# A displacement-attention and feed-forward layer: chunks of 2, 4, 4, 2, 2 and 2 token tiles instead of four of 4

**Trace summary.** One profiled execution on the slowest core, in us unless ns is written; L12 is line 12 of the kernel. 1 busy time (PEld: TensorE's weight loads), 2 busy tenths in 40 slices (PEclk: granted clock), 3 DMA queues, 4 the chain that ended last, 5 costly groups with the idle time before them and its releaser, 6 DMA issues.

```text
span 845.4 us, 12004 instructions; the slowest of 8 cores (835.4 to 845.4 us)
## 1 busy us (share of the span) xinstructions
PE 543.6 (64%) x3817; PEld 262.3 (31%) x3817; DVE 625.2 (74%) x826; ACT 656.0 (78%) x585; POOL 128.4 (15%) x127
## 2 busy tenths in 40 slices
PE   1865657224347565883664977658587787596966
PEld 1422123002113232431232423234243254343643
DVE  5485547566997878789997877998989887755551
ACT  0387789999999699999996999999989994310321
POOL 2412300000022100020131210003503002020112
PEclk9787878555669686896785999759889699698989
DMA  7866991100039415020176123304524600787011
GB/s 150 132 97 150 170 231 43 43 1 1 0 85 193 97 31 107 1 75 1 51 129 145 37 89 76 63 0 84 127 65 87 126 2 26 154 181 133 2 49 50
DMA packets 119376, 69.45 MB, mean 82 GB/s; under 512 B 101955, under 2 KB 103379, under 8 KB 119060
## 3 DMA queue, kind: packets, MB, share of 16 engines
q1 hardware_dynamic: 111940, 57.25, 29.2%
q0 software_dynamic: 7376, 11.44, 9.3%
HBM read 44.33 MB, written 19.01 MB: 75 GB/s over the span
## 4 chain that ended last, share of the span: by engine, by line
ACT 26%; PE 24%; DVE 20%; issue 14%; DMA 10%; SPq 3%; POOL 1%; DVEq 1%; ACTq 0%; POOLq 0%
ACT s_ring L861 13%; ACT s_ring L856 9%; DVE s_ring L660 8%; PE ps_q L1087 6%; PE ps_q L1068 6%; DMA VALbuf<-s_stage 5%; PE ps_q L1099 3%; PE ps_q L1112 3%; PE ps_x L1018 2%; DVE s_xk L745 2%; DVE s_mx L687 2%; DMA s_xt<-xs 2%; DVE s_bst L607 2%; SPq L556 2%; DMA s_bd<-BD 2%
## 5 line engine op out<-in xcount | busy, mean ns | idle before, releaser
L660 DVE TENSOR_TENSOR s_ring<-s_D 128x2048 bf16<-128x2048 bf16 x256 | 315.7, 1267 | 65.5 <-PE ps_x L1018 64.4
L861 ACT ACTIVATE s_ring<-s_ring,s_pcols 128x1024 bf16<-128x1024 bf16 x256 | 272.2, 1147 | 1.7 <-DVE s_ring L660 1.7
L856 ACT ACTIVATE s_ring<-s_ring,s_bdmgc 128x2048 bf16<-128x2048 bf16 x128 | 248.3, 1998 | 17.6 <-DVE s_ring L660 17.6
L1018 PE MATMUL ps_x<-s_ring,s_bd 128*32 128x512 bf16 x1024 | 100.4, 476 | 173.8 <-ACT s_ring L861 93.8
L497 POOL TENSOR_TENSOR s_rs<-s_ve,s_mhalf 128x1 f32<-128x1 f32 (+2 forms) x34 | 32.1, 945 | 442.5 <-DVE s_ve L612 442.5
L1018 PEld LDWEIGHTS ps_x<-s_ring,s_bd 128*32 128x32 bf16 x1024 | 19.3, 99 | 233.5 <-issue 233.2
L1087 PE MATMUL ps_q<-s_xk,s_wk 128*128 128x256 bf16 x512 | 72.9, 307 | 26.6 <-DVE s_xk L745 25.6
L1068 PE MATMUL ps_q<-s_wcp,s_stage 128*128 128x512 bf16 x256 | 74.2, 446 | 12.0 <-DVE s_stage L719 12.0
L485 POOL TENSOR_TENSOR s_x<-s_th,s_x 128x512 f32<-128x512 f32 x32 | 44.3, 1390 | 189.9 <-DVE s_th L763 189.8
L1087 PEld LDWEIGHTS ps_q<-s_xk,s_wk 128*128 128x128 bf16 x512 | 54.9, 110 | 47.6 <-issue 33.8
L1112 PE MATMUL ps_q<-s_wv,s_kact 128*128 128x512 bf16 x256 | 58.9, 379 | 5.4 <-ACT s_kact L897 4.1
(11 more groups left out here) (106 smaller groups left out, 686.8 us busy)
## 6 DMA issues: line engine op xcount, KB each, us to landing
s_x<-xs SPq DMA_DIRECT2D x19, 512.0 KB, 6.2
out<-s_x SPq DMA_DIRECT2D x16, 512.0 KB, 2.7
s_xt<-xs SPq DMA_DIRECT2D x13, 512.0 KB, 5.2
VALbuf<-s_stage SPq DMA_DIRECT2D x16, 256.0 KB, 4.1
s_v<-VALbuf SPq DMA_DIRECT2D x16, 256.0 KB, 3.7
Ebuf<-s_w SPq DMA_DIRECT2D x16, 256.0 KB, 4.0
s_wval<-W_val POOLq DMA_DIRECT2D x8, 256.0 KB, 9.9
s_wcp<-W_cproj POOLq DMA_DIRECT2D x8, 256.0 KB, 16.6
```

Of the source, the lines that this page charges most:

```text
L660: e.tensor_tensor(AP(s_ring[:, :].tensor, ring(G), [[NR * 2048, 128], [1024, 2], [512, 2], [1, 512]]), AP(d, 2 * pi * DW + 1 + j0, [[row, ...
L856: e.activation(out=at, in_=at, func=AF.Gelu, bias=s_bdmgc[:, 0:1]).then_inc(a_act, 1)
L861: k = e.activation(out=at, in_=at, func=AF.Gelu, bias=s_pcols[:, j:j + 1])
L1018: i = e.matmul(ps_x[32 * cg:32 * cg + 32, 512 * ht:512 * ht + 512], s_bd32[:, pi * 128 + v * 32:pi * 128 + v * 32 + 32], s_ring[:, at:at + ...
```

**Old kernel.**

| | us |
|---|---|
| median of 3 runs (lowest, highest) | 847.99 (845.46, 848.88) |
| the profiled execution, its time | 847.08 |
| its span, slowest core (all cores) | 845.4 (835.4 to 845.4) |
| first strain subtraction starts | 43.9 |
| last strain subtraction starts | 691.2 |
| last `gelu` ends, of 256 strain groups | 700.8 |
| ScalarE busy | 656.0 (78%) |
| VectorE busy | 625.2 (74%) |
| TensorE matmuls busy | 543.6 (64%) |

**Reference program.**

```python
def attention(x, ...):                     # x is layer-normed; 16 heads, 16 displacement dims, window 64
    disp = (x @ W_disp).reshape(B, T, nh, bd).transpose(0, 2, 1, 3)
    val  = (x @ W_val ).reshape(B, T, nh, hs).transpose(0, 2, 1, 3)
    strain = windows(disp, 64) - disp[:, :, :, None, :]          # [B, nh, T, 64, 16]
    bond   = gelu(strain @ W_strain + rel_emb @ W_pos) @ W_bond
    damage = sigmoid(gelu(strain @ W_dmg + b_dmg) @ W_dmg_out + b_dmg_out)
    weights = softmax(where(cmask, bond - 10.0 * damage, -inf), axis=-1)
    out = einsum('bntd,bntde->bnte', weights, windows(val, 64))
    return out.transpose(0, 2, 1, 3).reshape(B, T, C) @ W_cproj

def ffn(x, ...):                           # x_prev is x one token earlier
    xr = mu_r * x + (1.0 - mu_r) * x_prev
    xk = mu_k * x + (1.0 - mu_k) * x_prev
    return sigmoid(xr @ W_r.T) * (square(relu(xk @ W_k.T)) @ W_v.T)

x = x + attention(layernorm(x))
x = x + ffn(layernorm(x))
```

**Patch.** The tiles are cut into chunks of 2, 4, 4, 2, 2 and 2. In a chunk of two tiles a strain group of 2048 columns holds four window offsets of 256 columns (two kinds of 8 heads x 128 tokens x 2 tiles) instead of two of 512, so there are still 256 groups, 32 for a short chunk, and a bond `gelu` of a short chunk is four instructions of 512 columns. `lg` of a short chunk issues 16 matmuls of 256 columns instead of 8 of 512. `tanh`, `comb` and `sexp` come once per chunk (and offset block of 16) with a width that follows the chunk. The first `dsd0` projection covers 64 + 256 tokens in four steps instead of 64 + 512 in five. The order of all steps is made anew by the scheduler.

```diff
-NCH = 4
-NG = 64
+TILES = (2, 4, 4, 2, 2, 2)
+NCH = len(TILES)
+FIRST = [sum(TILES[:c]) for c in range(NCH)]
+BASE = [16 * t for t in FIRST] + [16 * NTILE]
+NGR = BASE[NCH]
...
+def group(G):
+    c = max(k for k in range(NCH) if BASE[k] <= G)
+    g, n = divmod(G - BASE[c], 4 * TILES[c])
+    half, q = divmod(n, 2 * TILES[c])
+    return c, g, 1 - half, q
...
-        add(("gelu", G), "act", 1.95 if G % 16 < 8 else 2.16, (("sub", G),), (), (), 0.0, 60.0)
+        add(("gelu", G), "act", 1.95 if pi else 2.16 if TILES[c] == 4 else 2.3, (("sub", G),), (), (), 0.0, 60.0)
...
-        if G % 16 == 7:
-            before = (("lg", m),) + ((("snorm", 4 * (c - 2) + 3),) if c >= 2 else ())
-            add(("tanh", c, G % NG // 16), "act", 1.15, before, (), (), 0.0, 0.0)
+        if q == 2 * TILES[c] - 1 and pi:
+            before = (("lg", m),) + ((("snorm", FIRST[c - 1] - 1),) if c >= 2 else ())
+            add(("tanh", c, g), "act", 0.28 * TILES[c], before, (), (), 0.0, 0.0)
...
-                    add(("dsd", c, hf, pi), "pe", 2.0, (("val", t, 1),) + ((("sub", NG * (c - 1) - 1),) if c > 1 else ()), ("Q",),
+                    add(("dsd", c, hf, pi), "pe", 2.0, (("val", t, 1),) + ((("sub", BASE[c - 1] - 1), ("xarg",)) if c > 1 else ()), ("Q",),
...
-            for k in range(5):
-                add(("dsd0", k), "pe", 2.2, tuple(("lnev", t) for t in range(-1, 4)) + (("wdsev", 6), ("wdsev", 7)), ("Q",), (), 0.0, 5.0)
+            for k in range(4):
+                add(("dsd0", k), "pe", 1.6, tuple(("lnev", t) for t in range(-1, TILES[0])) + (("wdsev", 6), ("wdsev", 7)), ("Q",), (), 0.0, 5.0)
...
-        add(("sexp", c), "act", 6.2, tuple(("smax", 4 * c + ts, 1) for ts in range(4)), (), (), 0.0, 9.0)
+        add(("sexp", c), "act", 2.6 + 0.9 * TILES[c], tuple(("smax", FIRST[c] + ts, 1) for ts in range(TILES[c])), (), (), 0.0, 9.0)
...
-                e.tensor_tensor(AP(s_ring[:, :].tensor, ring(G), [[NR * 2048, 128], [1024, 2], [512, 2], [1, 512]]),
-                                AP(d, 2 * pi * DW + 1 + j0, [[row, 128], [4, 2], [DW, 2], [1, 512]]),
-                                AP(d, 2 * pi * DW + 64, [[row, 128], [0, 2], [DW, 2], [1, 512]]),
+                e.tensor_tensor(AP(s_ring[:, :].tensor, ring(G), [[NR * 2048, 128], [2 * w, n], [w, 2], [1, w]]),
+                                AP(d, 2 * pi * DW + 1 + j0, [[row, 128], [4, n], [DW, 2], [1, w]]),
+                                AP(d, 2 * pi * DW + 64, [[row, 128], [0, n], [DW, 2], [1, w]]),
                                 ALU.subtract).then_inc(v_arg, 1)
...
-                    for i in range(2):
-                        j = 16 * g + 8 * (q % 2) + q // 2 + 4 * i
-                        at = s_ring[:, ring(G) + 1024 * i:ring(G) + 1024 * i + 1024]
+                    w = 256 * TILES[c]
+                    for i in range(2048 // w):
+                        j = offset(G, i)
+                        at = s_ring[:, ring(G) + w * i:ring(G) + w * i + w]
                         k = e.activation(out=at, in_=at, func=AF.Gelu, bias=s_pcols[:, j:j + 1])
...
-                for ht in range(2):
-                    for cg in range(4):
-                        at = ring(2 * m + cg // 2) + (cg % 2) * 1024 + ht * 512
-                        i = e.matmul(ps_x[32 * cg:32 * cg + 32, 512 * ht:512 * ht + 512],
-                                     s_bd32[:, pi * 128 + v * 32:pi * 128 + v * 32 + 32],
-                                     s_ring[:, at:at + 512], start=(v == 0), stop=(v == 3),
-                                     tile_position=(0, 32 * cg))
+                w = 128 * TILES[c]
+                for v in (q // 2,) if TILES[c] == 4 else (q, q + 1):
+                    for ht in range(2):
+                        first, last = (True, True) if TILES[c] == 4 else (ht == 0, ht == 1)
+                        for cg in range(4):
+                            at = ring(2 * m + cg // 2) + (cg % 2) * 1024 if TILES[c] == 4 else ring(2 * m + v - q) + cg * 512
+                            i = e.matmul(ps_x[32 * cg:32 * cg + 32, w * ht:w * ht + w],
+                                         s_bd32[:, pi * 128 + v * 32:pi * 128 + v * 32 + 32],
+                                         s_ring[:, at + ht * w:at + ht * w + w], start=(v == 0 and first), stop=(v == 3 and last),
+                                         tile_position=(0, 32 * cg))
```

More of the change, by code:

```diff
@@ L19 @@
 NTILE = 16
-NCH = 4
-NG = 64
+TILES = (2, 4, 4, 2, 2, 2)
[3 more added lines that the diff above has]
+NGR = BASE[NCH]
 NR = 6
+LW = 64 + 128 * TILES[0]
 DW = 64 + 512
@@ L29 @@
 AHEAD = 3
+CHUNK = [c for c in range(NCH) for _ in range(TILES[c])]
+def group(G):
[3 more added lines that the diff above has]
+    return c, g, 1 - half, q
 LANDING = {"ldx": 5.0, "vst": 3.0, "dump": 3.5, "read": 3.0, "ldv": 3.3, "ldx1": 3.0, "ldx2": 4.5, "out": 3.0}
@@ L52, in plan @@
         add(("wdtev", ht), "dve" if ht else "act", 0.9, (("wdt", ht),), (), (("wdt", ht),))
-    add(("pos",), "pe", 1.0, (("trl", 2),), ("Q", "Q"))
-    add(("posev",), "dve", 0.7, (("pos",), ("lns", 3)), (), (("pos",),))
+    add(("pos",), "pe", 1.0, (("trl", TILES[0] - 1),), ("Q", "Q"))
+    add(("posev",), "dve", 0.7, (("pos",), ("lns", TILES[0] - 1)), (), (("pos",),))
     for i in range(8):
@@ L57, in plan @@
         add(("wdsev", i), "dve" if i % 2 else "act", 0.7, (("wds", i),), (), (("wds", i),))
-    for G in range(NCH * NG):
-        c, m = G // NG, G // 2
+    for G in range(NGR):
+        (c, g, pi, q), m = group(G), G // 2
         before = (("gelu", G - NR),) if G >= NR else (("wds", 7), ("posev",))
-        if G % NG == 0:
-            before += tuple(("dsdev", c, hf, pi) for hf in (0, 1) for pi in (0, 1)) if c else tuple(("dsd0ev", k) for k in range(5))
+        if G == BASE[c]:
+            before += tuple(("dsdev", c, hf, k) for hf in range(TILES[c] // 2) for k in (0, 1)) if c else tuple(("dsd0ev", k) for k in range(4))
@@ L74, in plan @@
-        if G % 16 == 7:
-            before = (("lg", m),) + ((("snorm", 4 * (c - 2) + 3),) if c >= 2 else ())
-            add(("tanh", c, G % NG // 16), "act", 1.15, before, (), (), 0.0, 0.0)
-        elif G % 16 == 15:
-            add(("comb", c, G % NG // 16), "dve", 1.22, (("lg", m), ("tanh", c, G % NG // 16)), (), (), 0.0, 0.0)
+            if q == 1 and not pi:
+                before += (("tanh", c, g),)
+            elif q == 1 and (c, g) != (0, 0):
+                before += (("comb", c, g - 1) if g else ("comb", c - 1, 3),)
@@ L80, in plan @@
+            add(("lg", m), "pe", 0.8 if TILES[c] == 4 else 1.1, before, (), (f"ring{(G - 1) % NR}", f"ring{G % NR}"), 0.0, 0.0)
+        if q == 2 * TILES[c] - 1 and pi:
+            before = (("lg", m),) + ((("snorm", FIRST[c - 1] - 1),) if c >= 2 else ())
+            add(("tanh", c, g), "act", 0.28 * TILES[c], before, (), (), 0.0, 0.0)
+        elif q == 2 * TILES[c] - 1:
+            add(("comb", c, g), "dve", 0.3 * TILES[c], (("lg", m), ("tanh", c, g)), (), (), 0.0, 0.0)
     for c in range(NCH):
-        for ts in range(-1 if c == 0 else 0, 4):
-            t = 4 * c + ts
+        for ts in range(-1 if c == 0 else 0, TILES[c]):
+            t = FIRST[c] + ts
@@ L83, in plan @@
             k = (t + 2) % 2
-            if c == 0:
-                add(("ln", t), "dve", 1.8, (("lns", t - 2),) if t > 0 else (), (), (), 6 + 2 * (ts + 1), 10.0)
-            else:
-                add(("ldx", t), "sp", 0.1, (("lns", t - 1 if t > 4 else 0),) + ((("sub", NG * (c - 1) + 4),) if ts == 0 else ()))
-                add(("ln", t), "dve", 1.8, (("ldx", t), ("lns", t - 2)), (), (), 0.0, 10.0)
+            begun = (("sub", BASE[c - 1] + 4),) if c and ts == 0 else ()
+            if t >= 4:
+                add(("ldx", t), "sp", 0.1, (("lns", t - 1 if t > 4 else 0),) + begun)
+                add(("ln", t), "dve", 1.8, (("ldx", t), ("lns", t - 2)), (), (), 0.0, 10.0)
+            else:
+                add(("ln", t), "dve", 1.8, ((("lns", t - 2),) if t > 0 else ()) + begun, (), (), 6 + 2 * (t + 1), 10.0)
@@ L104, in plan @@
         if c == 0:
-            for k in range(5):
-                add(("dsd0", k), "pe", 2.2, tuple(("lnev", t) for t in range(-1, 4)) + (("wdsev", 6), ("wdsev", 7)), ("Q",), (), 0.0, 5.0)
+            for k in range(4):
+                add(("dsd0", k), "pe", 1.6, tuple(("lnev", t) for t in range(-1, TILES[0])) + (("wdsev", 6), ("wdsev", 7)), ("Q",), (), 0.0, 5.0)
                 add(("dsd0ev", k), "dve", 0.7, (("dsd0", k),), (), (("dsd0", k),), 0.0, 5.0)
     for c in range(NCH):
-        for ts in range(4):
-            t = 4 * c + ts
+        for ts in range(TILES[c]):
+            t = FIRST[c] + ts
             for ht in range(2):
@@ L114, in plan @@
                 add(("smax", t, ht), "dve", 2.3 if t == 0 else 1.46, (("str", t, ht),), (), (("str", t, ht),), 0.0, 9.0)
-        add(("sexp", c), "act", 6.2, tuple(("smax", 4 * c + ts, 1) for ts in range(4)), (), (), 0.0, 9.0)
-        for ts in range(4):
```

(101 more changed lines are left out.)

6 lines of the change are left out of this document (3 added, 3 removed).

**Outcome.** The kernel now needs 1.1% less time.

The changed kernel takes 838.88 us (median of 4, 837.79 to 841.37) against 848.43 us (median of 4, 845.46 to 852.2) for the kernel before: a ratio of 0.9889, 95% interval 0.9844 to 0.9935. It is faster by about 10 us (5 to 13 by the interval), where 36 us were forecast.

What follows compares the result with a forecast made beforehand. ScalarE was taken to limit the kernel until 701 us, then a softmax and feed-forward chain mostly on TensorE. Ring's end 701 + 15 + 10 + 5 - 7 = 724 us, with a tail of 90 near 814; predicted 812 us, range 788 to 834.

Steps and rivals of the forecast that it cites:

- the pair in the tail: Tail after the last Gelu: one of three feed-forward passes taken away, shortening it by about 45 us to some 100.
- the tail of 90: Tail length used in the sum: some 100 us with a pass gone, 80 if the backlog is smaller.
- the ring's end at 724: End of the ScalarE-limited ring: 701 + 15 + 10 + 5 - 7 = 724 us.
- Narrow Gelus: ScalarE in short chunks: 64 of 128 bond Gelus become four instructions of 512 columns, costing 6 to 32 us, likeliest 15.
- Work of the moved pair: ScalarE in the ring: the moved pair's evictions, four tanh of 0.59 us and some ten like them, about 10 us.
- Switches between Exp and Gelu: ScalarE in the ring: two more switches to Exp and back, perhaps 5 us.
- The start: Ring begins some 7 us earlier, since only two tiles and the halo must be normed first.
- waits at the handovers: Later chunks' first tanh waits for its logits buffer, 25 us at two boundaries; kernel about 870 us; slower overall given 0.08.

**Why the prediction was right in direction and too large by 27 us.**

**The main cause of the outcome.** The chunks of two take one pair of tiles out of the tail, which falls from 144.6 to 103.5 us, 41 us. For that the ring, which ScalarE limits, ends 35 us later, at 736.2 instead of 700.8 us. 41 less 35 is the 6 us between the two profiled spans; the medians differ by 10, and the profiled execution of the change was the slowest of its four (841.4 us). With the narrow Gelus of the short chunks made wide again (each with one offset's bias for two, everything else the same) the ratio to the kernel before fell from 0.9889 to 0.9725, and the ring ended at 720.1 us. So some 14 to 16 us of the 35 are the narrow Gelus (the intervals of the ratios leave about 5 us either way). The forecast was 812 us, its sum 814; of the 26 us from there to the profiled span of 839.7, the tail makes 13.5 and the ring's end 12.

**Right: the pair in the tail.** The prediction said that taking one feed-forward pass away would shorten the tail by about 45 us to some 100. It is 103.5, with passes at 759 and 810 us instead of 729, 782 and 815. The traces say where the 41 us are: from the ring's end to the last chunk's first pass it was 81.3 us and is 73.7, the 33.4 us from that pass to the last chunk's second are gone, and from the last pass to the end it is 29.9 and 29.8 us. With the last chunk short but four tiles before it (chunks of 2, 4, 4, 4 and 2), there were three passes again (736, 785, 823 us), two of them left over from the four; the tail was 134.9 us, and the kernel took 852.9 us against 851.0 for the one before: nothing gained.

**Wrong: the tail of 90.** The sum did not use the 100 but 90, for a smaller backlog, that is, less left over from the chunk before. This failed by 13.5 us: one pair is left over as before (its pass at 759 us, where it was 729). The logits of this last but one pair are complete at 648.2 us, and its pass starts at 759.4, 111 us later. Even the last pair, with no ring beside it, needs 73.7 us from the ring's end (736.2) to its pass (809.9) and 103.5 us to the end. The last ring lasts 88 us, so the pair before it could not be through when the ring ended. The passes were no slower: TensorE's granted clock in the tail was 0.83 against 0.89 before, but their first products took 5.2 and 5.6 us against 5.3 to 6.2. Nor is it shown that a smaller backlog would have helped: with chunks of 2, 4, 2, 2, 2 and 4 no pair was left over, and from the ring's end to the last chunk's first pass it was 80.5 us, against 81.3 in the kernel before with one left over (trips through DRAM stood on that chain instead, so this is no clean test). The length of these stages could have been read in the kernel before: the logits of its third chunk are complete at 536.6 us, and the first pass on them starts at 681 us.

**Wrong: the ring's end at 724.** The prediction added 15 + 10 + 5 us of new ScalarE work to the ring's end at 701 and took off 7 us for an earlier start. The ring ended at 736.2, another 12 us. The terms, as ScalarE's busy time:

- Narrow Gelus, taken as 15 us: 25.8 us (272.2 to 298.0). The range given, 6 to 32 us, held it (its upper end of 0.72 us for one makes 38, not 32); the pick of 15 came with no reason. The rows of the kernel before give more: 256 wide Gelus of 1147 ns are 294 us, but their busy time is 272.2, so each counts some 84 ns less than its mean; with 0.638 us for a narrow one (0.722 less 0.084) and 1.063 for a wide one, 64 groups would cost about 27 us more. In time they cost 16 us of ring (against the kernel with them made wide), since some 30% went into idle time. Put alone into the kernel before, four narrow Gelus for two in half of the bond groups cost 12 us (7 to 17), with 22.6 us of work.
- Work of the moved pair, taken as 10: ScalarE's work in the tail falls from 33.4 to 21.4 us, so 12.0.
- Switches between Exp and Gelu, taken as 5: 11 table loads of 1.283 us from the ring's start on instead of 7, so 5.1.
- More and narrower tanh on the logits, left out: 19.8 instead of 17.7 us, so 2.1.
- The start, taken as 7 us sooner: 4.5 (43.9 to 39.4).

The four ScalarE terms make 45.0 us; the ring's windows show 43.6 more (613.9 to 657.5; groups that overlap are counted twice in the sum), and 3.7 less idle (43.0 to 39.3). So the ring is 39.9 us longer, and with the start 4.5 us sooner its end is 35.4 us later. The step that failed is taking about 30 us of new work on an engine with almost no idle time, where it was 45. That the moved work beyond the Gelus costs time one for one was argued from these windows, not run alone; with the Gelus made wide, the ring was still 23 us longer than before (680.1 against 656.9), ScalarE's work 20.0 us more and its idle time 3 us more.

**Hardly seen: waits at the handovers.** The way to the other side was a late chunk whose first tanh waits for its buffer, 25 us at each of two boundaries. ScalarE's waits before tanh grew from 0.7 to 5.1 us, the longest 2.6, and were for logits of TensorE. ScalarE's idle time in the ring fell in all, by 7.2 us in the first chunk (14.4 to 7.2), where the ring starts; in the later chunks together it rose by 3.5 us (28.6 to 32.1). So six chunks for four added a few us of waiting at most, not 50. With chunks of 2, 4, 2, 2, 2 and 4 there was a wait at a handover, of another kind: the last chunk of four had the second half of its displacements 34 us after the chunk before it was done, and the kernel took 896.6 us. The order of sizes matters, and the change's order avoids this.

**What to carry to other kernels.**

Shortening the last chunk moves work out of the tail and into the loop before it; count what that loop's limiting engine then has to do more, term by term, before counting the tail as won. What is left in the tail follows from a tile's time through the stages behind the loop, set against the length of the last chunk's loop: here 103.5 us without the loop beside them against a loop of 88 us, so one pair was still in flight at its end, and two when the chunk before had four tiles. When a shorter chunk makes an instruction narrower, its fixed part is paid again: try to keep the width by another cut of the work before cutting the chunk.

**What the runs showed of the hardware.**

Four Gelus of 512 columns in a row take 2.56 us in the trace (eight took 5.01) and two of 1024 take 2.17. Over the kernel the 128 additional instructions made 25.8 us, 0.20 us each. The row's mean for one of 512 columns, 715 ns, is longer than the 0.61 us at which they follow each other ((5.01 - 0.715) / 7): they overlap, so a count times a mean (256 x 0.715 = 183 us) is more than the 161.5 us of busy time.

The Trainium skill, page "ScalarE: Activation LUTs", section "What ACT_TABLE_LOAD costs", gives about 280 ns + 0.833 ns per column for an activation with a bias column, and an overlap of about 93 ns between neighbours. An estimate by that page for 128 additional instructions is 128 x (280 - 93) ns = 24 us; this trace's 25.8 us agrees to 2 us, and so does its 715 ns beside the 707 of the page at 512 columns; its overlap is 0.715 - 0.61, about 0.10 us.
